# Adding a bias row to resident node rows: thirteen accumulating transfers replaced by forty-nine elementwise additions on GpSimd

### Which function is being tuned?

```python
def mlp(h):
    return jax.nn.relu(h @ w1 + b1) @ w2 + b2

def gnn(xn, row, col):
    msgs = mlp(xn[col])
    agg = segment_sum(msgs, row)
    return mlp(xn + agg)

xn = layernorm(x)
x = x + gnn(xn, src, dst, ...)   # the second mlp's + b2 falls on every row of x
x = x + ffn(layernorm(x), ...)
```

### Which lines change?

`b2` is loaded once into all 128 partitions (`b2_all`, 1 KB a partition, in the area whose other tenants are used later). GpSimd adds it to each of the 49 tiles of `X` by an elementwise addition, in the place of its program where it issued the additive transfers, and counts `s_xb2` by tiles. GpSimd waits for its own additions before it fetches the class windows. One unused semaphore goes.

```diff
+        b2_all = carve([D])
...
-        s_warm = sem("s_warm")
+        s_b2_all = sem("s_b2_all")
...
             e.memset(ones[:, :], 1.0).then_inc(s_xpad, 1)
+            e.dma_start(b2_all, b2.unsqueeze(0).broadcast_to([P, D])).then_inc(s_b2_all, 16)
...
             def add_b2(q):
                 a, z = tiles_of(q)[0], tiles_of(q)[-1] + 1
                 e.wait_ge(s_xn, z)
-                e.dma_start(X[:, a:z, :], b2.unsqueeze(0).unsqueeze(0).broadcast_to([P, z - a, D]), accum_op=ALU.add)\
-                    .then_inc(s_xb2, 16)
-
+                for t in range(a, z):
+                    e.tensor_tensor(X[:, t, :], X[:, t, :], b2_all, ALU.add).then_inc(s_xb2, 1)
+
+            e.wait_ge(s_b2_all, 16)
             for q in range(5):
                 add_b2(q)
...
             e.wait_ge(s_m, 1)
+            e.wait_ge(s_xb2, TILES)
             for b in range(2):
                 class_windows(b)
...
-            e.activation(R[:, 3, :], R[:, 1, :], ACT.Gelu).then_inc(s_warm, 1)
+            e.activation(R[:, 3, :], R[:, 1, :], ACT.Gelu)
...
-            e.wait_ge(s_xb2, 16 * STEPS)
+            e.wait_ge(s_xb2, TILES)
```

### What did one profiled run look like?

How to read it: one execution, slowest core, us unless ns; L and a number is a source line. 1 busy time by engine, 2 the same in 40 slices (tenths; PEclk the granted TensorE clock), 3 DMA queues, 4 the chain that set the end, 5 groups by cost and what they waited for, 6 DMA issues and landing times.

```text
span 1018.8 us, 15925 instructions
## 1 busy us (share of the span) xinstructions
PE 924.3 (91%) x5067; PEld 549.0 (54%) x5067; DVE 785.5 (77%) x2245; ACT 569.6 (56%) x1143; POOL 611.8 (60%) x635
## 2 busy tenths in 40 slices
PE   5899885979899999989999999999479999999996
PEld 2455543434554555545555555555256666766675
DVE  7889993997676776866776776875768788888995
ACT  6899952434354354445454455454278677566661
POOL 2102014666777777777777777777205667666774
PEclk8899987999999999999999999999979999999998
DMA  9944899333433443434434434333120000000001
GB/s 305 115 99 101 135 135 315 96 94 106 116 101 101 115 122 101 113 103 124 115 99 112 121 96 123 108 95 105 47 93 6 22 22 22 32 33 21 22 22 62
DMA packets 61739, 98.66 MB, mean 97 GB/s; under 512 B 9013, under 2 KB 47398, under 8 KB 61654
## 3 DMA queue, kind: packets, MB, share of 16 engines
q0 software_dynamic: 26640, 61.37, 25.4%
q1 hardware_dynamic: 34426, 35.31, 11.0%
q10 hardware_dynamic: 588, 0.93, 0.3%
HBM read 77.79 MB, written 19.78 MB: 96 GB/s over the span
## 4 chain that ended last, share of the span: by engine, by line
PE 54%; DVE 15%; POOL 10%; ACT 9%; issue 7%; DMA 4%; SPq 0%; DVEq 0%; ACTq 0%; POOLq 0%
PE bank L1325 16%; PE bank L1473 12%; PE bank L1459 11%; POOL G L865 10%; PE bank L1315 5%; PE bank L1306 4%; DMA zb_table<-G 3%; PE bank L1345 3%; DVE G L1908 2%; ACT XT L950 1%; ACT XT L924 1%; DVE G L1906 1%; ACT G L992 1%; ACT XT L914 1%; PE bank L1215 1%
## 5 line engine op out<-in xcount | busy, mean ns | idle before, releaser
L865 POOL DMA_INDIRECT G<-table,edge_row x355 | 355.3, 1001 | 114.5 <-issue 107.2
L1325 PE MATMUL bank<-G,MHL 128*128 128x512 f16 x1372 | 354.6, 381 | 0.0
L1010 ACT ACTIVATE G<-bank 128x512 f16<-128x512 f32 x343 | 204.0, 597 | 213.9 <-PE bank L1315 213.1
L1325 PEld LDWEIGHTS bank<-G,MHL 128*128 128x128 f16 x1372 | 133.2, 97 | 96.2 <-issue 2.8
L1908 DVE TENSOR_TENSOR G<-iota_two,in_cell 128x512 f16<-128x512 f16 x343 | 144.1, 420 | 0.0
L1315 PE MATMUL bank<-G 128*128 128x256 f16 x686 | 135.5, 279 | 7.1 <-DVE G L1908 6.9
L1906 DVE TENSOR_TENSOR G<-iota_two,in_cell 128x256 f16<-128x256 f16 x343 | 99.5, 290 | 41.7 <-PE bank L1315 16.6
L1473 PE MATMUL bank<-MHL 128*128 128x256 f16 (+1 forms) x1176 | 130.6, 273 | 0.5 <-DVE G L2179 0.3
L1473 PEld LDWEIGHTS bank<-MHL 128*128 128x128 f16 (+1 forms) x1176 | 115.2, 98 | 16.6 <-DVE MHL L2023 0.7
L1459 PE MATMUL bank<-G,MHL 128*128 128x512 f16 x528 | 115.9, 379 | 1.9 <-ACT G L1082 1.9
L1315 PEld LDWEIGHTS bank<-G 128*128 128x128 f16 x686 | 66.7, 99 | 89.4 <-DVE G L1908 12.3
(11 more groups left out here) (345 smaller groups left out, 1224.1 us busy)
## 6 DMA issues: line engine op xcount, KB each, us to landing
X<-in_L_gnn_b POOLq DMA_DIRECT2D x12, 512.0 KB, 13.1
zb_table<-G SPq DMA_DIRECT2D x12, 512.0 KB, 4.9
table<-MHL SPq DMA_DIRECT2D x12, 512.0 KB, 6.4
XT<-zb_table SPq DMA_DIRECT2D x12, 512.0 KB, 4.1
G<-table,edge_row POOLq DMA_INDIRECT x355
out<-G SPq DMA_DIRECT2D x11, 512.0 KB, 2.9
X<-in_x SPq DMA_DIRECT2D x2, 1536.0 KB, 14.7
X<-in_x SPq DMA_DIRECT2D x2, 1024.0 KB, 10.3
```

Of the source, the lines that this page charges most:

```text
L865: e.indirect_dma_start(rows[g % RING][:, j, :], None, table, bass.IndirectOffsetOnAxis(ap=edge_row[:, at:at + 1], axis=0),).then_inc(s_row ...
L1010: e.activation(blocks[c % ARING].rearrange("p a b -> p (a b)")[:, 0:n], bank[3 + c % 2][:, 0:n], ACT.Copy).then_inc(s_ev, 1)
L1325: ins = e.matmul(bank[1 + m][:, :], MHL[:, t, h * D + m * P:h * D + (m + 1) * P], blocks[c % ARING].rearrange("p a b -> p (a b)"), start=( ...
```

### What were the times without the change?

| what | value |
| --- | --- |
| median time | 1025.52 us |
| the profiled execution: time, span | 1020.57 us, 1018.8 us |
| granted TensorE clock, mean of the span | 0.964 |
| busy share of the span: TensorE, VectorE, ScalarE, GpSimd | 91%, 77%, 56%, 60% |
| 60 to 94 us: VectorE busy, ScalarE busy, GpSimd busy (us of 34), DMA share | 29.82, 33.77, 0.00, 0.37 |
| 94 to 150 us: VectorE busy, ScalarE busy, GpSimd busy (us of 56), DMA share | 53.08, 47.71, 12.42, 0.87 |
| the 13 additive transfers of b2: issues on GpSimd, total and mean | 16.6 us, 1417 ns |
| landing of the 512 KB transfers into X, 90 to 180 us, median | 23.1 us |
| landing of a `zb_table` store, median over the span; 90 to 180 us | 4.9 us; 17.9 us |
| sort passes of 512 columns, 15 to 160 us: minimum, maximum, mean of one | 692 ns, 686 ns |
| GpSimd addition of 128x256 floats to X in the last stage (L879), mean | 752 ns |

### Did it help?

The edit cost 1.3% of the run time.

The changed kernel took 1038.26 us (median of 10 runs, 1033.89 to 1043.38) against 1025.61 us for the kernel before (10 runs). The ratio is 1.0129, with a 95% interval of 1.0105 to 1.0154: 12.65 us slower, where 5.5 us slower was forecast and 1044 us was the upper bound.

What follows compares the result with a forecast made beforehand. Two chains, messages held by DMA engines and VectorE's sort, were taken to bound the kernel up to 150 us. Windows 14 us later, less slack, gave 6 us; faster landings returned about 1: 1025.5 + 5.5 = 1031 us, range 1018 to 1044.

Steps and rivals of the forecast that it cites:

- the direction: The whole kernel: slower than before, by 5.5 us, with a chance of 0.60 for slower.
- The cost per addition: VectorE's sort: 0.48 us of VectorE per GpSimd addition, three quarters of 49 meeting sort passes, 18 us in all.
- hold each other up: GpSimd and VectorE side by side: both slow down, GpSimd's additions stretching from 0.73 to 1.14 us each.
- The reason: Sort passes on VectorE: they have two SBUF inputs, so about three quarters of the additions should meet and delay them.
- What the key list's transfer gave back: End of the sort: the key list lands about 4 us after its issue instead of 8.14, returning some 4 us.
- the slack: Between the windows' last issue (163 us) and the first cells' split (172.95 us): about 7 to 8 us to absorb lateness.
- lateness of the windows: Behind the sort: the windows arrive about 14 us later, so the stage after starts 6 us later.
- The forecast gain of the messages: Messages before the first cells' split: with the hidden-part store near 4.9 us they end some 12 us sooner.
- the two terms: Up to the split: thirteen transfers removed, messages some 12 us sooner; 49 GpSimd additions added, 18 us on the sort.
- The prediction's way to the other side: Sort stage: additions fall into gaps or delay under 8 us, split about 7 us sooner, 1018 us; faster 0.30.

### Why the direction was right and the size wrong

The main cause: GpSimd's 49 additions hold VectorE, which is the engine that both chains of this stage, the sort and the messages, pass through. With the additions the sort takes 148.2 us from its first pass to the issue of the key list, where the kernel before took 130.2; with the additions left out it takes 130.3 us, and the kernel takes 1019.18 us instead of 1038.26. With each addition replaced by constant writes of about the same length the sort takes 129.9 us and the kernel 1018.85 us.

- **The cost per addition was right on the average, in part by luck.** The prediction charged 0.48 us of VectorE per addition, for three quarters of them: 18 us on the sort. Measured: the sort is 18.0 us longer, and VectorE's busy time grew by 21.3 us over the whole kernel, 0.43 us for each of the 49. It was read from one four-column operation late in the kernel that took 0.64 us beside an addition of GpSimd and 0.16 us after it. No one price holds for all of them: the row of 12 additions cost VectorE 9.09 - 0.62 = 8.5 us, or 0.71 us each, four additions at 138 us 0.47 us each, and four at 113 us, beside a flip and statistics, next to nothing. Nor did the two engines always hold each other up, as the prediction had it: in the row of 12 GpSimd's additions kept 0.69 us each while VectorE waited.
- **The reason was right as far as it goes.** The prediction named the sort passes' two SBUF inputs. Additions read SBUF and lengthen a pass of 0.62 us up to 9.09 us; writes of constants to SBUF leave it at 0.62 us. The Trainium skill, "SBUF — State Buffer", section "Who interferes with whom", says that a VectorE instruction with two SBUF inputs contends with a GpSimd instruction that reads SBUF, and not with one that only writes it; these runs agree. But two SBUF inputs are not the whole of it: the sort's bit flip, with one SBUF input, took 3.18 us beside four additions instead of 0.46 us, while another flip, at 113 us, and statistics with one SBUF input each kept their time. What sets these apart was not tried.
- **What the key list's transfer gave back was right.** 4 us were expected from its quicker landing; its wait fell from 8.14 to 3.46 us, 4.7 us.
- **The step that failed is the slack.** The prediction let 14 us of lateness of the windows (pieces of the sorted keys that GpSimd fetches) run against 7 to 8 us of slack before the first cells are split (the step behind the sort that leads to the gathers), and left 6 us. The slack rested on the messages: once freed from the slow stores they were to end some 12 us sooner, as a chain of their own. The windows came as forecast, 14.6 us later (their last issue at 177.03 us against 162.45). But the messages ended 13.4 us later instead of sooner (the last taken out at 181.54 us against 168.16), and the split waited for them: 187.25 us against 172.95, 14.3 us later. They are not a chain of their own. VectorE takes each message out of one of three PSUM banks, at a fixed place among its sort passes: TensorE waited 14.63 us for this while VectorE sat in the 9.09 us pass and what stands behind it, and the last messages could be taken out only after the sort, from 172.95 us on. So the sort's delay passed through the messages too, and there was no slack. The gathers began 14.35 us later, and nothing of it came back.
- **The forecast gain of the messages was too large even without the additions.** With neither transfers nor additions the last message was taken out at 161.52 us, 6.6 us sooner than before and not 12: the sort stands in front of the last ones there too.
- **A term that the prediction did not have is TensorE's clock.** After its 3.21 us wait TensorE ran the last messages at a granted clock of 0.50; without the additions, after a wait of 0.88 us, it ran them at 1.00. From the first of these to the last taken out it took 8.6 us against 6.3: some 2.3 us of the 20.5 us by which the cells were split later than without the additions. (The kernel with constant writes ran them at 0.60, in 7.9 us.)
- **What the two terms are worth.** Taking the transfers away is worth 5.6 us by itself (1024.79 to 1019.18 us with neither transfers nor additions), and the additions cost 1038.26 - 1019.18 = 19.1 us on top, in medians of two sessions. Their balance, 13.5 us, is only the changed kernel against the second session's time of before; no run had additions and transfers together, so it is no test of whether the two terms are independent. That none of the additions' delay was taken up shows in the first gather: 226.20 us without them and 246.16 with them, 20.0 us later, for a sort that is 17.9 us longer. The prediction's way to the other side, 1018 us if the additions cost little, is about what the kernel without additions took.
- **What the rest of the change costs is small.** Removing the load of the row as well gave 1017.62 against 1019.18 us, with intervals that overlap. The new wait and GpSimd's later program cost nothing that shows: the kernel with constant writes keeps both, at 1018.85 us.
- **How the additions are strung matters a little at most.** With the additions of three steps moved ahead of a wait, so that at most four stand in a row, the kernel took 1034.89 us. The 9.09 us pass was gone, but VectorE's busy time fell by only 2.8 us, and of the 5.6 us by which the cells were split sooner 2.5 came behind the sort, where TensorE's clock was 0.99 for the last messages.

From the first gather on the time is about the same in every kernel that was run: the median time less the start of the first gather is 791.9 to 793.8 us.

### What carries over to other kernels?

Work moved to an idle engine is not free if it holds up a full one. Here GpSimd additions that read SBUF cost a VectorE full of operations with two SBUF inputs about half of their own length on the average (0.43 us for one of 0.8 us), but from next to nothing to 0.71 us in single places. So look for the place where VectorE has slack, or runs operations that are not held. A delay has slack to run into only if the chain that ends last doesn't pass through the delayed engine; look for that engine's instructions in the other chain too, here the one that frees PSUM banks.

### What did the runs show of the hardware?

A waiting VectorE pass can be held through a whole row of GpSimd additions, not just one: 9.09 us beside 12 additions in 8.22 us, and 3.32 us beside four. An operation with one SBUF input, a tensor_scalar on int32, was held too: 3.18 us beside four additions, where it took 0.46 us before. In other places of the same kernel the two engines took turns, with operations of 1.1 to 1.2 us and additions of 1.07 us. What decides between the two was not tried. The accumulating transfers were not free either, though GpSimd only issued them: with them a `zb_table` store took 17.9 us to land between 90 and 180 us, and without them 3.0 us; but only 5.6 us of that showed in the time.
